# Attention block: three quarters of each numerator tile transposed by DMA, one quarter by TensorE

**Profiler page.** One profiled execution on the slowest core, in us unless ns is written; L12 is line 12 of the kernel. 1 busy time (PEld: TensorE's weight loads), 2 busy tenths in 40 slices (PEclk: granted clock), 3 DMA queues, 4 the chain that ended last, 5 costly groups with the idle time before them and its releaser, 6 DMA issues.

```text
span 587.6 us, 11509 instructions; the slowest of 8 cores (578.5 to 587.6 us)
## 1 busy us (share of the span) xinstructions
PE 450.2 (77%) x4490; PEld 247.1 (42%) x4490; DVE 406.5 (69%) x609; ACT 367.6 (63%) x442; POOL 333.1 (57%) x312
## 2 busy tenths in 40 slices
PE   0039978598887988798976987768788887878766
PEld 0024534254543544355543544335454444444442
DVE  1598655576789987588967777538767767778621
ACT  2537253698867867578866776648666666666600
POOL 1366173476678966577756576526656545555621
PEclk9977878778888789899999889869978989989879
DMA  8923003699999999999999999968999999999993
GB/s 194 234 73 108 2 18 92 147 171 201 195 174 169 182 180 170 199 164 185 175 172 190 166 163 173 177 138 171 184 192 173 185 194 220 197 213 209 214 184 108
DMA packets 290998, 97.76 MB, mean 166 GB/s; under 512 B 271232, under 2 KB 283520, under 8 KB 290944
## 3 DMA queue, kind: packets, MB, share of 16 engines
q1 hardware_dynamic: 288784, 97.02, 87.4%
q10 hardware_dynamic: 2160, 0.01, 0.2%
HBM read 13.12 MB, written 4.19 MB: 29 GB/s over the span
## 4 chain that ended last, share of the span: by engine, by line
DMA 41%; PE 31%; DVE 10%; issue 6%; SPq 5%; POOL 4%; ACT 2%; ACTq 1%; DVEq 0%; POOLq 0%
DMA PT<-PHL 36%; PE AV L521 10%; PE FB L477 10%; PE SC L499 9%; DMA bp<-in_L_conv_proj_b_dram 4%; SPq L396 2%; SPq L382 2%; DVE xc L858 2%; DVE nmax L886 2%; PE SC L477 1%; DVE PHL L893 1%; DVE V L825 1%; POOL V L1036 1%; POOL PT L1022 1%; DVE yf L880 1%
## 5 line engine op out<-in xcount | busy, mean ns | idle before, releaser
L1041 POOL TENSOR_TENSOR PHL<-Pr,PHL 128x512 f16<-128x512 f32 x128 | 184.2, 1440 | 144.4 <-ACT PHL L675 144.1
L675 ACT ACTIVATE PHL<-Pr 128x1024 f16<-128x1024 f32 x128 | 135.3, 1057 | 99.3 <-DMA PT<-PHL 97.0
L886 DVE TENSOR_REDUCE nmax<-SC 128x1 f32<-128x1024 f32 x128 | 156.0, 1219 | 30.2 <-PE SC L499 29.4
L665 ACT ACTIVATE Pr<-SC,nbias,sscale 128x1024 f32<-128x1024 f32 x128 | 152.9, 1195 | 37.9 <-DVE nbias L887 29.7
L521 PE MATMUL AV<-V,PT 128*128 128x65 f16 (+1 forms) x3072 | 121.0, 198 | 69.9 <-DMA PT<-PHL 69.7
L893 DVE TENSOR_TENSOR PHL<-Pr,PHL 128x512 f16<-128x512 f32 x128 | 111.4, 870 | 79.9 <-ACT PHL L675 79.2
L521 PEld LDWEIGHTS AV<-V,PT 128*128 128x128 f16 x3072 | 112.8, 101 | 117.9 <-DMA PT<-PHL 75.4
L499 PE MATMUL SC<-QK 128*128 128x512 f16 x512 | 146.2, 413 | 17.8 <-issue 8.6
L477 PE MATMUL FB<-XN,Wqkv 128*128 128x512 f16 x360 | 105.0, 425 | 6.9 <-DVE yf L880 3.4
L499 PEld LDWEIGHTS SC<-QK 128*128 128x128 f16 x512 | 45.8, 103 | 57.0 <-issue 31.2
L477 PEld LDWEIGHTS FB<-XN,Wqkv 128*128 128x128 f16 x360 | 37.4, 107 | 61.5 <-issue 28.7
(11 more groups left out here) (100 smaller groups left out, 373.9 us busy)
## 6 DMA issues: line engine op xcount, KB each, us to landing
QK<-nat SPq DMA_DIRECT2D x64, 128.0 KB, 2.6
xc<-in_x_dram SPq DMA_DIRECT2D x8, 512.0 KB, 5.9
QK<-nat SPq DMA_DIRECT2D x64, 64.0 KB, 2.0
xres<-in_x_dram SPq DMA_DIRECT2D x16, 256.0 KB, 3.8
out_dram<-xres SPq DMA_DIRECT2D x16, 256.0 KB, 3.3
QK<-in_L_conv_qkv_w_dram SPq DMA_DIRECT2D x6, 512.0 KB, 16.5
PT<-PHL SPq DMA_TRANSPOSE x128, 4.8
PT<-in_L_conv_proj_w_dram SPq DMA_DIRECT2D x1, 1024.0 KB, 20.6
```

The costliest lines, as they stand in the source:

```text
L665: nc.scalar.activation(Pr[:, n % 2], SC[:, n % 2, :], ACT.Exp, bias=nbias[:, n % 4:n % 4 + 1], scale=sscale[:, 0:1]).then_inc(e_done, 1)
L675: nc.scalar.activation(PHL[:, n % NPHL, HI], Pr[:, n % 2], ACT.Copy).then_inc(ph_done, 1)
L886: chain(v.tensor_reduce(nmax[:, q:q + 1], SC[:, i % 2, :], AX.X, ALU.max, negate=True))
L1041: v.tensor_tensor(PHL[:, n % NPHL, LO, DVE_LO:], Pr[:, n % 2, DVE_LO:], PHL[:, n % NPHL, HI, DVE_LO:], ALU.subtract).then_inc(pl_pool, 1)
```

**Starting point.**

| what | before |
|---|---|
| time, median of 3 runs (lowest to highest) | 585.64 us (585.6 to 586.48) |
| the profiled execution's own time | 589.37 us |
| span of its slowest core / of all cores | 587.6 us / 578.5 to 587.6 us |
| granted TensorE clock of the slowest core / of all cores | 0.888 / 0.846 to 0.91 |
| busy: PE | 450.2 us (77%) |
| busy: VectorE (DVE) | 406.5 us (69%) |
| busy: ScalarE (ACT) | 367.6 us (63%) |
| busy: GpSimd (POOL) | 333.1 us (57%) |
| DMA queue q1: MB, share of 16 engines' span | 97.02 MB, 87.4% |
| transposes PT<-PHL in the main loop | 128, issued from 112.0 to 562.6 us |

**Task.**

```python
# x: (16, 512, 32, 32) f32; per image t = 1024 positions, c = 512 channels
xg = x.reshape(b, 32, -1)                       # 32 groups of 16 channels
xn = (xg - mean) * rsqrt(var + 1e-5) * gn_w + gn_b
qkv = einsum('oc,bct->bot', qkv_w, xn) + qkv_b  # 1536 x 1024
q, k, v = split(qkv.reshape(b * 8, 192, t))     # 8 heads of 64 channels
weight = softmax(einsum('bct,bcs->bts', q * scale, k * scale))
a = einsum('bts,bcs->bct', weight, v)
out = x + einsum('oc,bct->bot', proj_w, a) + proj_b
```

**Patch.** Of the 1024 numerator columns of a tile, the first 768 (6 blocks of 128) go the old way: two f16 parts in `PHL`, one DMA transpose into `PTD`. The second part of these 768 columns is written by GpSimd alone. The last 256 columns (2 blocks) are transposed by TensorE straight from `Pr` in f32 into a PSUM bank `TP`; ScalarE reads `TP` into the first f16 part in `PTE`, and VectorE writes the second part from `TP` and the first. `TP` has one buffer for all tiles. PSUM has no bank to spare, so `AV` shrinks from two banks to one, and the weighted sum of the first tile of a group of four now waits for the division of the group just before it, not of the one before that.

```diff
@@ -115,7 +115,8 @@
 LAG = 3
 NPT = 4
 NPHL = 3
-DVE_LO = 512
+ND = 6
+DC = ND * 128
 VW = 72
 SLOTS = 4
 NUMBER = {item: F for F, item in enumerate(FILLERS)}
...
@@ -191,8 +192,9 @@
         Wp = sb("Wp", [P, 2, KC, C], F16)
         XN = sb("XN", [P, 2, 2, KC, T], F16)
         V = sb("V", [P, 2, ST * HEADS * VW + ST * C], F16)
-        PT = sb("PT", [P, NPT, 2, ST, P], F16)
-        PHL = sb("PHL", [P, NPHL, 2, T], F16)
+        PTD = sb("PTD", [P, NPT, 2, ND, P], F16)
+        PTE = sb("PTE", [P, NPT, 2, ST - ND, P], F16)
+        PHL = sb("PHL", [P, NPHL, 2, DC], F16)
         AT = sb("AT", [P, 2, KC, T], F16)
         xc = sb("xc", [P, KC, T], F32)
         Pr = sb("Pr", [P, 2, T], F32)
...
@@ -251,10 +253,11 @@
         OUTS = [AT[:], XN[:, 0]]
 
         SC = ctx.enter_context(nc.psum_tensor("SC", [P, 2, T], F32))
-        AV = ctx.enter_context(nc.psum_tensor("AV", [P, 2, HALF], F32))
+        AV = ctx.enter_context(nc.psum_tensor("AV", [P, HALF], F32))
+        TP = ctx.enter_context(nc.psum_tensor("TP", [P, 4, P], F32))
         OT = ctx.enter_context(nc.psum_tensor("OT", [P, HALF], F32))
         FB = ctx.enter_context(nc.psum_tensor("FB", [P, HALF], F32))
-        SUMS = AV[:, :, 0:4 * (D + 1)].rearrange("p g (k d) -> p g k d", d=D + 1)
+        SUMS = AV[:, 0:4 * (D + 1)].rearrange("p (k d) -> p k d", d=D + 1)
         wbank = SC[:].rearrange("p a (b m c) -> p (a b) m c", b=2, c=P)
         HEAD_BANKS = [FB[:], OT[:]]
         TAIL_BANKS = [SC[:, m // 2, (m % 2) * HALF:(m % 2 + 1) * HALF] for m in range(4)]
...
@@ -376,10 +381,8 @@
             def turn_numerators(n):
 
                 wait(sp, av_tile, n - NPT + 1)
-                sp.wait_ge(ph_done, n + 1)
-                sp.wait_ge(pl_dve, n + 1)
-                sp.wait_ge(pl_pool, n + 1)
-                sp.dma_start_transpose(PT[:, n % NPT].rearrange("p a s t -> p (a s) t"),
+                sp.wait_ge(pl_done, n + 1)
+                sp.dma_start_transpose(PTD[:, n % NPT].rearrange("p a s t -> p (a s) t"),
                                        PHL[:, n % NPHL].rearrange("p a t -> p (a t)")).then_inc(turned[n % NPT], 16)
 
             def stack_qk(F, b, pair, n):
...
@@ -500,6 +503,14 @@
                                                 K[:, STACK[pair], a, cols], start=start, stop=not start)
                 last.then_inc(s_done, 1)
 
+            def transposes(n):
+
+                pe.wait_ge(e_done, n + 1)
+                wait(pe, tl_done, n)
+                for c in range(ND, ST):
+                    last = nc.tensor.transpose(TP[:, c - ND, :], Pr[:, n % 2, c * P:(c + 1) * P], id32[:])
+                last.then_inc(t_done, 1)
+
             def weighted_sum(n):
 
                 b, i = n // STEPS, n % STEPS
...
@@ -511,14 +522,16 @@
                     pe.wait_ge(ones_set, b + 1)
                 if k == 0:
 
-                    wait(pe, on_done, count - 1)
-
+                    wait(pe, on_done, count)
+
+                pe.wait_ge(tl_done, n + 1)
                 pe.wait_ge(turned[n % NPT], 16 * (n // NPT + 1))
                 for c in range(ST):
                     for pp, pv in PRODUCTS:
                         cols = D if pv == LO else D + 1
                         v = VL[:, b, c, h] if pv == LO else VH[:, b, c, h, 0:D + 1]
-                        last = nc.tensor.matmul(SUMS[:, count % 2, k, 0:cols], PT[:, n % NPT, pp, c, :], v,
+                        pt = PTD[:, n % NPT, pp, c, :] if c < ND else PTE[:, n % NPT, pp, c - ND, :]
+                        last = nc.tensor.matmul(SUMS[:, k, 0:cols], pt, v,
                                                 start=(c == 0 and pp == pv), stop=(c == ST - 1 and pp == LO))
                 last.then_inc(av_tile, 1)
 
...
@@ -571,6 +584,8 @@
                         scores(b, i + 1)
                     elif b == 0:
                         scores(1, 0)
+                    if n >= 1:
+                        transposes(n - 1)
                     item, lo, hi = portion(b, i)
                     if item:
                         if lo == 0:
...
@@ -593,6 +608,7 @@
 
 
             last = IMAGES * STEPS
+            transposes(last - 1)
             weighted_sum(last - 3)
             outputs_transposed(IMAGES * 16 - 2)
             weighted_sum(last - 2)
...
@@ -657,8 +673,8 @@
             def numerators(n):
 
                 act.wait_ge(nb_done, n + 1)
-                wait(act, pl_dve, n - 1)
-                wait(act, pl_pool, n - 1)
+                wait(act, pl_done, n - 1)
+                wait(act, t_done, n - 1)
                 if n == 1:
 
                     act.wait_ge(filler_out, len(HEAD_FILLERS))
...
@@ -672,7 +688,13 @@
 
                     m = n - NPHL
                     act.wait_ge(turned[m % NPT], 16 * (m // NPT + 1))
-                nc.scalar.activation(PHL[:, n % NPHL, HI], Pr[:, n % 2], ACT.Copy).then_inc(ph_done, 1)
+                nc.scalar.activation(PHL[:, n % NPHL, HI], Pr[:, n % 2, 0:DC], ACT.Copy).then_inc(ph_done, 1)
+
+            def transposed_hi(n):
+
+                act.wait_ge(t_done, n + 1)
+                wait(act, av_tile, n - NPT + 1)
+                nc.scalar.activation(PTE[:, n % NPT, HI], TP[:, 0:ST - ND], ACT.Copy).then_inc(th_done, 1)
 
             def outputs_read(count):
                 pair, _ = group_of(count // 16, count % 16)
...
@@ -744,6 +766,8 @@
                     n = b * STEPS + i
                     numerators(n)
                     numerators_hi(n)
+                    if n >= 1:
+                        transposed_hi(n - 1)
                     if n % 4 == 1 and n >= 9:
                         outputs_read(n // 4 - 2)
                     item = finished(n - 1)
...
@@ -757,6 +781,7 @@
                                 sum_pass(1, 1, kc)
                             if i == PARTS_STEPS[kc]:
                                 normalised_hi(1, kc)
+            transposed_hi(IMAGES * STEPS - 1)
             for count in (IMAGES * 16 - 2, IMAGES * 16 - 1):
                 outputs_read(count)
 
...
@@ -887,18 +912,18 @@
                 v.tensor_scalar(nbias[:, q:q + 1], nmax[:, q:q + 1], sscale[:, 0:1], LOG_PS, ALU.mult, ALU.add) \
                     .then_inc(nb_done, 1)
 
-            def numerators_lo(n):
-
-                dve.wait_ge(ph_done, n + 1)
-                v.tensor_tensor(PHL[:, n % NPHL, LO, 0:DVE_LO], Pr[:, n % 2, 0:DVE_LO],
-                                PHL[:, n % NPHL, HI, 0:DVE_LO], ALU.subtract).then_inc(pl_dve, 1)
+            def transposed_lo(n):
+
+                dve.wait_ge(th_done, n + 1)
+                v.tensor_tensor(PTE[:, n % NPT, LO], TP[:, 0:ST - ND], PTE[:, n % NPT, HI], ALU.subtract) \
+                    .then_inc(tl_done, 1)
 
             def normalised_outputs(count):
 
                 dve.wait_ge(av_tile, 4 * (count + 1))
-                chain(v.reciprocal(rinv[:, count % 2, :], SUMS[:, count % 2, :, D]))
+                chain(v.reciprocal(rinv[:, count % 2, :], SUMS[:, :, D]))
                 wait(dve, ot_done, count)
-                v.tensor_tensor(on[:], SUMS[:, count % 2, :, 0:D],
+                v.tensor_tensor(on[:], SUMS[:, :, 0:D],
                                 rinv[:, count % 2, :].unsqueeze(2).to_broadcast([P, 4, D]),
                                 ALU.mult).then_inc(on_done, 1)
 
...
@@ -963,12 +988,14 @@
                         row_max(b, i + 1)
                     elif b == 0:
                         row_max(1, 0)
+                    if n >= 1:
+                        transposed_lo(n - 1)
                     item = finished(n)
                     if item:
                         filler_scaled(item)
-                    numerators_lo(n)
                     if b == 0 and i in NORM_STEPS:
                         normalised(1, NORM_STEPS.index(i))
+            transposed_lo(IMAGES * STEPS - 1)
             for item in DRAIN_FILLERS:
                 filler_scaled(item)
             normalised_outputs(IMAGES * 16 - 1)
...
@@ -1038,8 +1065,8 @@
             def numerators_lo(n):
 
                 pool.wait_ge(ph_done, n + 1)
-                v.tensor_tensor(PHL[:, n % NPHL, LO, DVE_LO:], Pr[:, n % 2, DVE_LO:],
-                                PHL[:, n % NPHL, HI, DVE_LO:], ALU.subtract).then_inc(pl_pool, 1)
+                v.tensor_tensor(PHL[:, n % NPHL, LO], Pr[:, n % 2, 0:DC],
+                                PHL[:, n % NPHL, HI], ALU.subtract).then_inc(pl_done, 1)
 
             def residual_with_bias(k):
                 m = PROJ_ORDER[k][3]
```

More of the change, by code:

```diff
@@ L235, in bass_groupnorm_attention_kernel @@
             .rearrange("p (m c) -> p m c", c=C)
-        wpn = PT[:].rearrange("p a b c t -> p (a b c t)").bitcast(F32)[:, 0:4 * C] \
+        wpn = PTD[:].rearrange("p a b c t -> p (a b c t)").bitcast(F32)[:, 0:4 * C] \
             .rearrange("p (m c) -> p m c", c=C)
@@ L298, in bass_groupnorm_attention_kernel @@
         ph_done = sem("ph_done")
-        pl_dve = sem("pl_dve")
-        pl_pool = sem("pl_pool")
+        pl_done = sem("pl_done")
```

(7 more changed lines are left out.)

**Predicted.** DMA transposes bound the loop at 3.55 us a tile, then TensorE would at 3.45: 0.10 us over 128 tiles, about 13 us, less 2 to 3 us at the end, gives 585.6 - 10 = 575.5 us, range 560 to 594.

**After the run.** Run time went down by 9.3%.

The kernel after is faster: the ratio to the kernel before is 0.907, with a 95% interval of 0.897 to 0.917. Its executions took 529.19 and 535.02 us, against 586.06 us, the median of before beside it. The forecast was 575.5 us with a range of 560 to 594, so the direction was right and the size was not.

A forecast was written before the change was run, and what follows sets the result against it.

The forecast's parts named there:

- DMA sets the pace before, and TensorE has room: Main loop before: DMA transposes bind at about 3.55 us a tile, while TensorE is busy 2.9 to 3.0 us.
- TensorE's need of 3.3 to 3.4 us per tile, and 3.45 with waits: Main loop after: TensorE's 2.9 to 3.0 us a tile plus 0.38 for two transposes, some 3.45 with in-order waits.
- The allowance for waits: TensorE in the main loop: waits of an in-order engine raise 3.3 to 3.4 us a tile to some 3.45.
- The end: Behind the last tiles: a longer chain takes 2 to 3 us back from the gain of about 13 us.
- three quarters of 3.55 us, 2.7 us, as the new DMA time of a tile: DMA transposes in the main loop: by size alone 3.55 falls to about 2.7 us a tile, so DMA stops setting the end.
- The other engines: Main loop: ScalarE 0.2 us more a tile, GpSimd from 1.44 to about 2.0 us, VectorE lighter; none passes TensorE.
- The feared side: Main loop: one TP buffer and one AV bank tie engines into a cycle; 3.65 us a tile, about 598 us; slower 0.25.

**Why the forecast had the direction right and the size wrong.**

**The main cause.** The kernel before was bound mainly by the queue that carries the transposes and the stacking of q and k, and the change took load off it. Moving two of eight blocks of every tile from DMA to TensorE cut the queue's time (its share of the 16 engines times the span) from 514 to 431 us, and the time from 586.06 to 529.19 and 535.02 us. With the side parts of the change alone (GpSimd writing the whole second part, one bank for the sums) and all eight blocks on DMA, the kernel took 593.04 us (1.0071 of before); with seven blocks on DMA 558.91 and 565.58 us (0.9503); with six the ratio is 0.907. About 30 us come off with each block. What in the queue's path limits it, its packets, the sync engine's issuing, or the buffers that it waits for, stays open.

**Right: DMA sets the pace before, and TensorE has room.** The forecast read this from the landings in the chain of waits. Two TensorE transposes per tile, added to the kernel with the side parts alone while DMA kept everything, cost 4.3 us (597.36 against 593.04 us) and not the 28 us that 128 times their 0.22 us would cost a full engine.

**The step that failed: TensorE's need of 3.3 to 3.4 us per tile, and 3.45 with waits.** The forecast took TensorE's busy time per tile in the trace of before, 2.9 to 3.0 us, as work that stays, added 0.38 us for the transposes, and let the sum set the pace of the whole loop. Measured, the tile took 3.19 us, and TensorE was busy for 3.00 us of it. Between 110 and 510 us, on each slowest core, the traces give:

| us per tile | before | forecast | after |
|---|---|---|---|
| tiles (score matmuls / 4) | 450 / 4 = 112.5 | | 501 / 4 = 125.25 |
| TensorE busy | 328.25 / 112.5 = 2.92 | 3.35 | 375.92 / 125.25 = 3.00 |
| TensorE idle | 71.75 / 112.5 = 0.64 | 0.10 | 24.08 / 125.25 = 0.19 |
| sum | 3.56 | 3.45 | 3.19 |

- The transposes cost 0.22 us a tile in the chain at clock 1.00 and 0.26 us at about 0.81. The forecast divided the busy time of transposes that stood among waits, 9.0 us by 48, and got 0.19 for one.
- The work that was there already fell from 2.92 to about 3.00 - 0.23 = 2.77 us a tile. Two things go into it. Behind a wait the 24 matmuls of a weighted sum held the chain for 0.90 us, in an unbroken stream 0.72 us, both at clock 1.00. And the granted clock was higher: between 290 and 350 us it was 0.94 on the slowest core before and 1.00 on that of after. Busy time per tile there went from 47.71 / 16 = 2.98 us to 56.34 / 19.5 = 2.89 us with the transposes in it. How the fall divides between the two was not measured apart.
- The allowance for waits was too small, 0.10 for a measured 0.19 us.

The first two outweigh the third by about 0.26 us a tile, 33 us over 128 tiles. The end was forecast 2 to 3 us longer; from the issue of the last DMA transpose to the end it became 3.5 us shorter (25.0 to 21.5 us). These two make up most of the gap between 575.5 us and the 529 to 535 measured.

The Trainium skill (TensorE: Matmul & The Clock Gate, Step-by-step: what each phase is for) says that the array's draining after one matmul overlaps the filling of the next, so that a stream costs less than its latencies suggest. The trace agrees, with 0.72 us for 24 weighted-sum matmuls that are listed at 194 to 196 ns each.

**A second step that failed: three quarters of 3.55 us, 2.7 us, as the new DMA time of a tile, so that DMA no longer sets the end.** In a stretch with nothing between them ten transposes took 29.64 us before the change, 2.96 us each; the rest of the 3.55 us is shared with other DMAs, which the change leaves alone. In a stretch of 7 transposes and 16 stacking DMAs (on core 0 of each kernel) the time went from 29.11 to 27.15 and 25.66 us with 8, 7 and 6 blocks on DMA; that last one is 3.67 us a tile, more than the forecast's 3.45. TensorE did not set it: with its transposes done twice the same stretch took 26.08 us, with its whole path (the transposes, ScalarE's read of them, VectorE's second part) left out 26.77 us. The forecast's sum stopped at TensorE, so it had no term for these stretches.

**The other engines were sized well enough.** ScalarE's two instructions take 845 + 368 ns where one took 1057, 0.16 us more against 0.2 forecast. GpSimd's 1649 ns is below the 2.0 us forecast. Neither passed TensorE, but the sync engine's wait for GpSimd's second part grew from 13.5 to 59.7 us.

**The feared side did not come.** One TP buffer and one bank for the sums were the risk of a slower kernel. In the loop of after, from 130 to 500 us, TensorE's matmuls and weight loads waited 0.3 and 1.3 us in all for the division, and the weight loads of its transposes 0.2 us for the exponential; no wait of the transposes for the TP buffer is listed. Between 247 and 254 us the chain is TensorE without a gap.

**What sets the time after the change** is mixed. Where transposes follow each other with no stacking between, it is TensorE: from about 229 to 271 us doing its transposes twice raised 16 tiles from 42.30 to 45.23 us, and on core 0 leaving its path out brought 10 tiles from 26.28 to 23.13 us. In the mixed stretch above it is the queue. Over the whole kernel the doubled transposes took 537.26 and 538.29 us against 529.19 and 535.02, and leaving the TensorE path out 528.61 us. The clocks of these kernels differ. Between cores at nearly the same clock (0.957 to 0.970 without the path, 0.965 to 0.984 with the transposes doubled) the average spans are 516.0 and 533.6 us, 17.6 us for four transposes a tile of the 56 us that a full engine would need. So, as an estimate, TensorE's path sets the pace for about a third of the loop. Whether the queue's limit is the packets or the issuing was not settled: with the stacking issued by ScalarE the kernel took 614.87 and 617.07 us, as ScalarE itself became late. The sync engine also waited 94.0 us in before and 83.3 us in after for the weighted sums that free its target buffers; more buffers were not tried.

**What to carry to other kernels.**

- Busy time per tile of an engine that often waits is not its need. Take its need from a stretch where it runs without a gap, and read the granted clock beside it.
- When a queue carries several kinds of transfers, size the relief by the queue's time (share times span) and by stretch. Here 83 us less on the queue became 54 us less span.
- One point more on the scale (seven blocks besides six and eight) told more about the cause than the totals with the new work removed or doubled, since the granted clocks of those two kernels were not that of after. Comparing the same stretch of the list in every kernel, and cores at a like clock, made those two runs readable.

**What the runs showed of the hardware.**

The granted clock did not follow TensorE's load in a simple way. From 120 to 200 us, three kernels on their slowest cores: before had 0.71 to 0.81, after 0.81 and the kernel with doubled transposes 1.00, all with TensorE busy for most of the time. Two windows of after and then of the doubled kernel (busy time and count of PE, clock, DMA share, GB/s):

```profile
140.00:150.00 10.00, 10.00 (x106) 0.81 0.90 156
150.00:160.00 10.00, 10.00 (x109) 0.81 0.83 153
```

```profile
140.00:150.00 10.00, 9.42 (x110) 1.00 0.88 159
150.00:160.00 10.00, 9.73 (x136) 1.00 0.83 148
```

0.81 lies between the two levels, 1.2 GHz (0.5) and 2.4 GHz (1.00). In the kernel after it was steady: in the chain of waits four score matmuls took 1.05 us each time from 202 to 213 us, and 0.86 us from 216 to 223 us, at 1.00. Over the eight cores the doubled kernel had 0.965 to 0.984 in both executions, after 0.916 to 0.933 in its two. Two TensorE transposes of a tile held the chain for 0.26 us at 0.81 and 0.22 us at 1.00, so they follow the clock as the other matmuls do. The Trainium skill (TensorE: Matmul & The Clock Gate, Part 4: PE-mode transpose) says that the fast clock does not engage for transposes; mixed with matmuls, four f32 transposes a tile did not keep the clock from 1.00 here. What lifted it was not isolated. In the kernel without the TensorE path six cores had 0.957 to 0.970 and ended at 511.2 to 518.4 us, two had 0.914 and 0.918 and ended at 523.4 and 526.6 us. The averages are 9 us apart, so with the queue relieved the time goes with this clock.
